# Local attention: the minimum of each query and head is subtracted in PSUM by TensorE instead of by VectorE

## The edit

VectorE no longer subtracts the minimum. It writes the negated minimum as two bfloat16 halves (128 x 16 each), and TensorE adds both to the scores in PSUM, by eight matmuls of the identity with each minimum broadcast over its 64 keys. ScalarE's exponential then reads the four PSUM banks instead of the tile in SBUF. The next batch's scores wait for that exponential instead of for the subtraction. The matmuls are placed in TensorE's order as the fourth part of the diff shows.

```diff
-        sa = late[:, 5456:7504].rearrange("p (a n) -> p a n", a=2)
+        least = late[:, 5456:5520].bitcast(BF16).rearrange("p (a b m g) -> p a b m g", a=2, b=B, m=4)
...
                 else:
-                    pe.wait_ge(s["a_sub"], b)
+                    pe.wait_ge(s["a_exp"], b)
...
+            def local_shift(b):
+                pe.wait_ge(s["a_min"], b + 1)
+                for m in range(4):
+                    for a in range(2):
+                        mm = pe.matmul(ps[:, 4 + m, 0:256], identb[:],
+                                       least[:, a, b, m, :, None].broadcast_to([128, 4, 64]),
+                                       start=False, stop=a == 1, skip_group_check=True)
+                mm.then_inc(s["a_sub"], 1)
...
             local_scores(0)
             query_key(1)
             value_windows(2)
+            local_shift(0)
             stack_last()
             value_windows(3)
             local_scores(1)
             local_turn(0)
+            local_shift(1)
             local_scores(2)
             local_values(0)
             local_turn(1)
+            local_shift(2)
             local_heads(0)
             local_project(0)
             local_scores(3)
             local_values(1)
+            local_shift(3)
             local_turn(2)
...
                 act.wait_ge(s["a_sub"], b + 1)
                 if b >= 2:
                     act.wait_ge(s["a_tr"], b - 1)
-                act.activation(pa[:, b % 2, :], sa[:, b % 2, :], ACT.Exp, scale=-1.0).then_inc(s["a_exp"], 1)
+                act.activation(pa[:, b % 2, :].rearrange("p (m n) -> p m n", m=4), ps[:, 4:8, 0:256], ACT.Exp, scale=-1.0).then_inc(s["a_exp"], 1)
...
                 link(dve.tensor_reduce(amin[:, b, :, :], scores, AX_X, ALU.min))
-                if b >= 2:
-                    dve.wait_ge(s["a_exp"], b - 1)
-                dve.tensor_tensor(sa[:, b % 2, :].rearrange("p (m g n) -> p m g n", m=4, g=4), scores,
-                                  amin[:, b, :, :, None].broadcast_to([128, 4, 4, 64]), ALU.subtract
-                                  ).then_inc(s["a_sub"], 1)
+                link(dve.tensor_scalar(least[:, 0, b, :, :], amin[:, b, :, :], -1.0, None, ALU.mult))
+                dve.scalar_tensor_tensor(out=least[:, 1, b, :, :], in0=amin[:, b, :, :], scalar=-1.0,
+                                         in1=least[:, 0, b, :, :], op0=ALU.mult, op1=ALU.subtract
+                                         ).then_inc(s["a_min"], 1)
```

More of the change, by code:

```diff
@@ L181, in perceiver_block @@
             oT_fill oT_copied xo_done x1_done xT_fill xT_done ctx_bn z_full z_hi r_seq p_hi u_inv passed_dve
-            passed_pool passed_sp passed_pe passed_act a_fill a_s a_sub a_exp a_tr a_trc a_pv a_o a_oT a_oTc
+            passed_pool passed_sp passed_pe passed_act a_fill a_s a_min a_sub a_exp a_tr a_trc a_pv a_o a_oT a_oTc
             a_y a_x2 r_log r_exp f_y f_r f_t f_a f_b f_m f_hi f_lo f_out prhl_done prT_fill prT_done sel_done f_last w_in w_high w_low out_sent ready_out""".split()
@@ L814, in local_scores @@
                                            qs[own, g, b * 128 + 32 * j:b * 128 + 32 * j + 32],
-                                           ks[own, g, b, 32 * j:32 * j + 64], start=False, stop=g == 3,
+                                           ks[own, g, b, 32 * j:32 * j + 64], start=False, stop=False,
                                            skip_group_check=True)
                 mm.then_inc(s["a_s"], 1)
+            def local_shift(b):
[6 more added lines that the diff above has]
+                mm.then_inc(s["a_sub"], 1)
             def local_turn(b):
```

## What the kernel has to compute

```python
def _L0_attn_ref(x, Wq, bq, Wk, bk, Wv, bv, Wo, bo):
    ...
    q = proj(Wq, bq)
    k = proj(Wk, bk)
    v = proj(Wv, bv)
    scores = jnp.einsum('bhqd,bhkd->bhqk', q, k) / np.sqrt(dk).astype(np.float32)
    idx = jnp.arange(S)
    local = jnp.abs(idx[:, None] - idx[None, :]) <= WINDOW // 2
    scores = jnp.where(local[None, None], scores, jnp.float32(-1000000000.0))
    attn = jax.nn.softmax(scores, axis=-1)
    out = jnp.einsum('bhqk,bhkd->bhqd', attn, v)
    out = out.transpose(0, 2, 1, 3).reshape(B, S, D)
    return out @ Wo + bo
...
x = x + _L0_attn_ref(_layernorm(x, axis=-1), ...)
```

## The kernel as it stood

| what | before |
|---|---|
| time, median of 3 runs (lowest to highest) | 324.51 us (322.34 to 324.68) |
| time of the profiled execution | 324.1 us |
| its span, first to last instruction | 322.2 us |
| TensorE busy, share of the span | 82% |
| VectorE | 71% |
| ScalarE | 41% |
| mean granted TensorE clock | 0.894 |
| local attention, first scores to last residual | 243.5 to 283.4 us of the span |

### Profiler output for the unedited kernel

How to read it: one execution, slowest core, us unless ns; L and a number is a source line. 1 busy time by engine, 2 the same in 40 slices (tenths; PEclk the granted TensorE clock), 3 DMA queues, 4 the chain that set the end, 5 groups by cost and what they waited for, 6 DMA issues and landing times.

```text
span 322.2 us, 7204 instructions
## 1 busy us (share of the span) xinstructions
PE 263.3 (82%) x2271; PEld 144.3 (45%) x2271; DVE 228.1 (71%) x403; ACT 132.3 (41%) x205; POOL 126.3 (39%) x199
## 2 busy tenths in 40 slices
PE   3999676866877899999999999996496566569994
PEld 2644222533434335555446353643375455343553
DVE  5787989696879967575655656565267677759984
ACT  1577577102020165655645455543143422124541
POOL 3757787439300154433444544442620000011551
PEclk9999799597597999999999999998778957558999
DMA  6401000240000010000000000000000000000000
GB/s 186 142 3 33 21 14 0 72 200 1 3 2 1 2 35 11 4 2 0 0 0 0 0 2 0 0 2 0 3 1 2 2 2 2 0 0 3 0 2 33
DMA packets 5706, 6.33 MB, mean 20 GB/s; under 512 B 1584, under 2 KB 4784, under 8 KB 5552
## 3 DMA queue, kind: packets, MB, share of 16 engines
q1 hardware_dynamic: 5536, 5.98, 5.9%
q10 hardware_dynamic: 144, 0.00, 0.0%
HBM read 5.65 MB, written 0.26 MB: 18 GB/s over the span
## 4 chain that ended last, share of the span: by engine, by line
PE 44%; DVE 26%; issue 10%; POOL 10%; ACT 4%; DMA 2%; DVEq 1%; POOLq 1%; SPq 0%; ACTq 0%
PE ps L602 4%; DVE qq L1261 4%; PE ps L656 3%; POOL reg L404 3%; PE ps L605 3%; DVE reg L1354 3%; PE ps L698 3%; DVE reg L1383 3%; PE ps L520 3%; PE ps L673 3%; PE ps L522 3%; PE ps L521 3%; PE ps L700 2%; PE ps L699 2%; DVE reg L1389 2%
## 5 line engine op out<-in xcount | busy, mean ns | idle before, releaser
L404 POOL CAST reg<-reg 128x512 f16<-128x512 f32 x64 | 50.7, 792 | 85.9 <-PE ps L700 55.9
L1383 DVE TENSOR_TENSOR reg<-reg 128x512 f16<-128x512 f32 x64 | 43.9, 695 | 34.5 <-POOL reg L404 34.5
L970 ACT ACTIVATE qq<-ps 128x1024 f16<-128x1024 f32 (+6 forms) x43 | 28.7, 685 | 35.6 <-PE ps L748 10.4
L1022 ACT ACTIVATE reg<-ps,reg 128x512 f32<-128x512 f32 x48 | 31.5, 686 | 23.0 <-DVE reg L1383 17.4
L970 ACT ACTIVATE reg<-ps 128x1024 f16<-128x1024 f32 (+2 forms) x24 | 18.1, 754 | 47.2 <-PE ps L571 36.2
L1354 DVE TENSOR_REDUCE reg<-ps 128x1024 f32 x24 | 28.7, 1222 | 4.5 <-PE ps L605 3.4
L602 PE MATMUL ps<-zcT,qq 128*128 x96 | 22.8, 328 | 8.6 <-DVE reg L1354 4.2
L1389 DVE SCALAR_TENSOR_TENSOR reg<-ps,reg 128x1024 f16<-128x1024 f32 x16 | 19.5, 1221 | 8.3 <-ACT reg L1027 8.3
L444 POOL TENSOR_TENSOR rsl<-rsl,neghalf 128x3 f32<-128x3 f32 (+1 forms) x4 | 2.8, 704 | 55.8 <-DVE rsl L1200 55.8
L1027 ACT ACTIVATE reg<-ps 128x1024 f16<-128x1024 f32 x16 | 16.4, 1023 | 17.6 <-PE ps L656 15.0
L605 PE MATMUL ps<-mkb,identb 128*128 128x512 bf16 x48 | 22.1, 460 | 0.0
(11 more groups left out here) (241 smaller groups left out, 571.2 us busy)
## 6 DMA issues: line engine op xcount, KB each, us to landing
reg<-in_L_ffn_w SPq DMA_DIRECT2D x1, 2112.0 KB, 7.9
raw<-in_ctx SPq DMA_DIRECT2D x6, 128.0 KB, 2.2
reg<-in_L_xattn_Wkv SPq DMA_DIRECT2D x2, 256.0 KB, 4.7
reg<-in_L_xattn_Wq SPq DMA_DIRECT2D x1, 512.0 KB, 6.2
reg<-in_L_xattn_Wkv SPq DMA_DIRECT2D x1, 512.0 KB, 7.1
wo_s<-in_L_xattn_Wout SPq DMA_DIRECT2D x1, 512.0 KB, 8.3
xs<-in_x SPq DMA_DIRECT2D x1, 256.0 KB, 5.2
qq<-reg SPq DMA_DIRECT2D x16, 4.0 KB, 1.8
```

What stands on the lines that cost most here:

```text
L404: pool.tensor_copy(ph[:, k, :], p32[:, k, :]).then_inc(s["p_hi"], 1)
L970: return act.activation(o, i, ACT.Copy)
L1022: act.activation(p32[:, k, :], ps[:, k, :], ACT.Exp, bias=bias, scale=XSCALE).then_inc(s["exp_done"], 1)
L1383: dve.tensor_tensor(pl[:, k, :], p32[:, k, :], ph[:, k, :], ALU.subtract).then_inc(s["p_ready"], 1)
```

## Forecast, written ahead of the run

The prediction took the order of work in the local attention, with one set of score banks and no engine full, to set the pace; four terms (+1.7, +0.4, +1.5, +0.9) sum to +4.5 us: 329.0 us, range 326.0 to 331.5.

## On the chip

Slower: a run takes 0.61% more time than it did.

The changed kernel took 326.36 us (median of 20 runs, 324.14 to 329.39) beside 324.60 us of the kernel before (20 runs, 322.00 to 325.98): 1.0061 of before, 95% interval 1.0031 to 1.0090. In a later comparison on one chip, beside other kernels, it took 326.24 us beside 323.73 us: 1.0097, interval 1.0060 to 1.0134. It is slower, by 1.8 us in the first comparison and by 2.5 us in the second (medians; by the ratios 2.0 and 3.1 us). The ratios leave out runs more than 1.5% above the fastest of their kernel: one of the 20 of the changed kernel here, and further on one or none of a kernel, except three of the twelve with turn 2 ahead.

What follows compares the result with a forecast made beforehand.

Steps and rivals of the forecast that it cites:

- first term: Batch 1's scores must follow batch 0's exponential, which frees the banks: 2.0 us less some 0.3 from the earlier split, +1.7.
- Second term: Ahead of batch 1's exponential, short operations plus eight matmuls (1.6 us with hand-offs) replace the 1.23 us VectorE pass: +0.4.
- Third term: Batch 2's matmuls stand on TensorE behind values 0 and batch 1's transposition; its exponential, second high copy, first projection slip: +1.5.
- Fourth term: On TensorE, the transposition of batch 2's probabilities stands behind batch 3's matmuls at the low clock: +0.9 us.
- VectorE's saving of 0.8 us a batch: In local attention, two short operations replace a 1.23 us VectorE pass per batch, so VectorE gains 0.8 us each.
- The rival of 321.3 us: VectorE counts in local attention: four 0.8 us savings arrive, holds fall into idle time; faster by over 1% had 0.05.

Runs made afterwards that it cites:

- turn 2 ahead: Changed kernel with batch 2's transposition ahead of batch 3's eight matmuls on TensorE, two ScalarE copies ahead of batch 3's exponential: 323.59 us beside 323.61, 0.9999 of before.

## Looking back

### Why the prediction was wrong

The direction was right, and the mechanism in outline: the kernel is slower because the step from minimum to exponential now passes through TensorE's order and holds the score banks, while most of VectorE's saving falls into idle time. The size was off: +4.5 us and 329.0 us were forecast; +1.8 us and 326.36 us were measured (2.0 us by the ratio of 1.0061), and in a second comparison +2.5 us (3.1 by the ratio of 1.0097).

The step that failed is the first term of the sum: the scores of batch 1 must wait until the exponential of batch 0 has read the banks, for which the forecast added 1.7 us. Between the profiles before and after it cost 0.40 us. The wait is real, but batch 0's exponential came 1.69 us sooner than in the profile before, and not 0.3 us, as the forecast had it. Of the 1.69, 1.03 us was a low clock that the profiled execution of the kernel before held and a second one did not, and 0.66 the shorter VectorE work.

The main cause of the outcome is the order on TensorE: the matmuls that add the minimum of batches 2 and 3 stand in it behind one transposition of probabilities and ahead of the next. The transposition of batch 2's probabilities stands behind batch 3's eight matmuls, which wait for batch 3's minimum, and so it starts 3.53 us after the value matmuls of batch 1, which it had followed at 0.83 us. With that transposition put ahead of them, and its copies on ScalarE ahead of batch 3's exponential, all else of the change kept, the time was 0.9999 of before (0.9964 to 1.0034), beside 1.0061 and 1.0097 with the order as changed. Holding the banks until the exponential is a cost of its own: added alone to the kernel before, it gave 1.0108 (1.0053 to 1.0163; four runs). By the place where the lag grows between second profiles of both kernels (one more profiled execution of each), 1.4 of 3.5 us arise in the first two batches, where the banks are held, and 2.1 behind them, at the matmuls of batches 2 and 3.

That the reordered kernel is level with before does not make the wait the whole cost. From the value matmuls of batch 1 to those of batch 2 it took 5.66 us; the changed kernel takes 8.10 there, the kernel before 6.50. So the new order takes away the 1.60 us that the change adds there and gains 0.84 us more, which is VectorE's saving on batch 3 (from the start of the minimum to the division 1.56 instead of 2.40 us). This makes up for a part of what the held banks cost. Its clock was also higher (a mean of 0.916 over its twelve runs, beside 0.899 of the kernel before), and how much of the time that gave is not shown.

Point by point, beside the profile the prediction was read from. All starts are counted from the first scores; a lag is how much later the changed kernel is.

- First term, batch 1's scores must follow batch 0's exponential, less 0.3 us from an earlier split of queries and keys on VectorE: +1.7 forecast, +0.40 measured (7.64 instead of 7.24 us). The forecast added the wait to the times of one execution, in which the clock of 244 to 250 us was 0.81 and the last stacking (sixteen matmuls ahead of the value copies that this exponential follows) took 1.89 us, and took those to stay. In the changed kernel the clock was 1.00 and the stacking took 1.06, so that exponential started at 6.47 us instead of 8.16. A second profile of the kernel before had 1.00 and 1.08 there too, its exponential started at 7.13 and batch 1's scores at 6.21; beside that profile the term is 1.43 us, since the shorter VectorE work alone lets the exponential start 0.66 us sooner, not 0.3.
- The forecast also read that the next batch's scores start about 0.1 us after the subtraction. That holds for batch 2 alone (0.14 us); batch 1's started 3.39 and batch 3's 3.66 us after it, behind other work on TensorE. In the changed kernel batch 3's scores start 1.47 us after batch 2's exponential ends, so the longer hold costs nothing there.
- Second term, short operations and matmuls in place of the subtraction ahead of batch 1's exponential: +0.4 forecast, about 0 measured. From minimum to exponential it is 0.27 us longer than in that second profile (2.79 instead of 2.52), but the low half of batch 0's transposed probabilities, behind it, lags by 1.39 us, no more than batch 1's scores already did. Eight matmuls took 1.05 and 1.9 us, as the forecast's estimate of 1.0 to 1.9 has it; that estimate is not the double of the rows of four (0.60 and 1.06 us), which would be 1.2 to 2.1.
- Third term, batch 2's matmuls behind the transposition of batch 1's probabilities push the first projection: +1.5 forecast. Beside the profile before, the lag grows from 0.27 us at the value matmuls of batch 0 to 1.66 at the projection: 1.39. Right, at the low clock in which these matmuls fell (1.91 us); where the clock was 1.00 they took 1.04, so the size is in part luck.
- Fourth term, the transposition of batch 2's probabilities behind batch 3's matmuls: +0.9 forecast; the lag grows to 2.59 us at batch 2's low half: 0.93. Right, though small beside the 2.7 us by which that transposition starts later after the value matmuls of batch 1, because the low half had slack before. By the last residual 0.4 us come back: the sum in the trace is 2.15 us.
- VectorE's saving of 0.8 us a batch: right in size (228.1 to 224.7 us busy, 3.4 in all), and it did not reach the end. The rival of 321.3 us needed it to. It came to use only where the order let it: 0.84 us of it with the transposition put ahead, while the first batches lagged there as in the changed kernel (value matmuls of batch 0 at 14.96 us).

Between second profiles of both kernels the sum is 1.4 + 0.0 + 1.3 + 0.8 = 3.5 us, the fourth term counted to the last residual (at 41.66 instead of 38.16 us); between the first ones it is 2.15. The times, 2.0 and 3.1 us by the ratios, have intervals of 1.0 to 2.9 and 1.9 to 4.3 us. So 0.7 us of the forecast 4.5 were too much in the first two terms by either profile, another 1.0 us in the first term was a low clock that the execution before held and the one after did not, and what is left between traces and times is within the intervals.

Where the clock falls is not fixed by the program here: the same kernel has 0.81 and 1.00 in one stretch. The Trainium skill, page "TensorE: Matmul & The Clock Gate", section "What's actually happening", says that the activity monitor runs freely and does not start with the kernel; these two profiles agree. The Trainium skill, in the same page's section "Architectural detail: the array is 16× 32×32, not 1× 128×128", says that TensorE's queue can pull weight loads ahead of matmuls under way. The trace agrees: in the changed kernel the weight loads of batch 2's transposition start at 269.66 us, before its first matmul at 269.87 and while batch 3's matmuls run. Neither its loads nor its matmuls passed the wait for batch 3's minimum.

Open remains how the excess of one execution splits between the held banks and TensorE's order: with TensorE adding the minimum for batches 0 and 1 alone the kernel took 1.3 us more than before, for batches 2 and 3 alone 2.6, and for all four 2.0 to 3.1, with intervals of a microsecond and more each way. Open is also what the new place of the copies on ScalarE gave without that of the transposition, as the two were moved together.

### What to carry to other kernels

Work moved to an engine with free time still takes a place in that engine's order: look at what stands behind it and was ready, and put that ahead. If the move also makes a buffer stay taken until a later step, the hold has a price by itself. And before a term is added to a row, ask whether the row holds something of that execution alone, such as a low clock; a second profile of the same kernel tells.

### What the runs showed of the hardware

- The profiled stretch of one and the same kernel moved by 1.4 us between two executions (last residual 39.58 and 38.16 us after the first scores), 1.0 us of it by batch 1's scores, ahead of which the clock of 244 to 250 us was 0.81 in one and 1.00 in the other. With the clock at 1.00 instead of about 0.5, eight matmuls of 256 columns took 1.04 instead of 1.91 us and eight transpositions 1.09 instead of 1.97.
- ScalarE's exponential of 128 x 1024 took 1.02 us from PSUM and 1.06 from SBUF. The Trainium skill, page "VectorE: DVE Perf Modes", section "The TRN2 errata — SBUF-src ops pay a fixed extra latency per instruction", gives ScalarE a smaller fixed cost from PSUM than from SBUF; these rows agree, by 0.04 us.
